# Row maxima of two tiled attentions: a ring of single banks for the looks, the maximum as a query row in the last one

**Profile.** How to read it: one execution, slowest core, us unless ns; L and a number is a source line. 1 busy time by engine, 2 the same in 40 slices (tenths; PEclk the granted TensorE clock), 3 DMA queues, 4 the chain that set the end, 5 groups by cost and what they waited for, 6 DMA issues and landing times. The chain is left out here.

```text
span 2576.1 us, 30503 instructions
## 1 busy us (share of the span) xinstructions
PE 2238.0 (87%) x12294; PEld 741.9 (29%) x12294; DVE 985.3 (38%) x1557; ACT 1612.7 (63%) x1106; POOL 453.3 (18%) x202
## 2 busy tenths in 40 slices
PE   6999997689979858888799999999999847788797
PEld 2333332244446512222211111111111112222365
DVE  5667763154421366665211011011111146666111
ACT  1999899223322214444499999999999723444433
POOL 0577657200100004555200000000000000000000
PEclk9899999889989969888899999999999967888899
DMA  1000000226641030000100000100000000000010
GB/s 39 9 5 5 5 1 0 107 105 214 208 195 41 0 66 1 1 1 1 41 3 1 25 16 1 31 10 1 1 1 1 2 9 1 1 1 1 20 33 25
DMA packets 28990, 78.95 MB, mean 31 GB/s; under 512 B 3584, under 2 KB 18832, under 8 KB 26784
## 3 DMA queue, kind: packets, MB, share of 16 engines
q1 hardware_dynamic: 15032, 30.91, 4.1%
q0 software_dynamic: 4384, 29.56, 3.3%
q10 hardware_dynamic: 9448, 16.70, 1.8%
HBM read 71.61 MB, written 5.59 MB: 30 GB/s over the span
## 5 line engine op out<-in xcount | busy, mean ns | idle before, releaser
L1613 ACT ACTIVATE crat_E<-banks 128x1536 f32<-128x1536 f32 x544 | 749.4, 1461 | 20.7 <-PE banks L1513 6.8
L1529 PE MATMUL banks<-crat_E,crat_vst 128*32 128x512 f32 x3264 | 436.2, 607 | 0.2 <-ACT crat_E L1613 0.2
L1513 PE MATMUL banks<-crat_Q,mid_arena 52*128 52x512 bf16 x1632 | 329.3, 385 | 21.3 <-ACT crat_E L1613 17.1
L1640 DVE COPY crat_vst<-all_crossV 128x96 f32<-128x96 f32 x136 | 34.2, 252 | 640.7 <-PE banks L1529 640.6
L1276 ACT ACTIVATE rotat_E<-banks 128x2048 f32<-128x2048 f32 x64 | 120.1, 1877 | 178.0 <-PE banks L1167 178.0
L427 POOL TENSOR_TENSOR dist_wsum<-dist_wsum,dist_D 128x1024 f32<-128x1024 f32 x92 | 217.3, 2362 | 8.2
L1276 ACT ACTIVATE lastat_E<-banks 128x2048 f32<-128x2048 f32 x64 | 120.1, 1877 | 146.1 <-PE banks L1167 145.9
L1318 DVE TENSOR_REDUCE rotat_mx<-banks 128x1 f32<-128x512 f32 x256 | 164.9, 686 | 101.4 <-PE banks L1146 101.4
L1318 DVE TENSOR_REDUCE lastat_mx<-banks 128x1 f32<-128x512 f32 x256 | 164.8, 686 | 98.0 <-PE banks L1146 98.0
L345 DVE TENSOR_SCALAR dist_D<-banks,dist_k 128x512 f32<-128x512 f32 x256 | 178.6, 747 | 52.0 <-PE banks L213 52.0
L1513 PEld LDWEIGHTS banks<-crat_Q,mid_arena 52*128 52x128 bf16 x1632 | 60.1, 93 | 442.5 <-ACT crat_E L1613 317.1
(11 more groups left out here) (258 smaller groups left out, 2652.5 us busy)
## 6 DMA issues: line engine op xcount, KB each, us to landing
mlp_M<-in_mask POOLq DMA_DIRECT2D x28, 800.5 KB
mid_arena<-cross_k SPq DMA_DIRECT2D x42, 204.0 KB
moe_W<-in_experts SPq DMA_DIRECT2D x16, 512.0 KB, 3.6
mid_arena<-in_rot_tables ACTq DMA_DIRECT2D x8, 1024.0 KB, 18.1
mlp_C<-in_ctx SPq DMA_DIRECT2D x17, 384.0 KB, 4.4
cross_k<-mlp_kp ACTq DMA_DIRECT2D x17, 288.0 KB, 2.4
mlp_row<-in_mask POOLq DMA_DIRECT2D x1, 3202.0 KB, 12.9
mlp_M<-in_mask POOLq DMA_DIRECT2D x1, 3202.0 KB
```

What stands on the lines that cost most here:

```text
L1513: last = pe.matmul(PS[:, 3 * (at % 2) + k, :], K[s:s + ROWS, 2 * (g % 2) + pair, c * P:(c + 1) * P], Q[s:s + ROWS, 2 * g + pair, qh * HALF ...
L1529: last = pe.matmul(PS[32 * j:32 * j + 32, 6 + ps % 2, :], vst[:, (ps * STEPS + c // 3) % 3, c % 3, j, :], E[:, at // 3 % NE, at % 3, :], s ...
L1613: act.activation(flat(E[:, at % NE, :, :]), flat(PS[:, 3 * (at % 2):3 * (at % 2) + 3, :]), ACT.Exp, scale=CROSS_SCALE).then_inc(s_e, 1)
```

**Timings so far.**

| | us |
|---|---|
| median of 3 runs | 2575.0 (2574.62 to 2585.75) |
| the profiled execution, its own time | 2577.73 |
| its span, first to last instruction | 2576.1 |
| mean granted clock of TensorE | 0.927 of 2.4 GHz |

**Reference program.**

```python
# "rot": L1 self-attention, rotated queries and keys; head width 64 before the
# repeat, and K is repeated along the last axis
xq = rope(q @ Wq); xk = rope(kv @ Wk); xv = kv @ Wv
scores = softmax(xq @ xk * scale, axis=-1)
out = (scores @ xv).transpose(0, 2, 1, 3).reshape(batch, seq_len, -1) @ Wo
# "last": attention inside the last feed-forward block, head width 8
attn = softmax(einsum('bhnd,bhmd->bhnm', q, k) / sqrt(8), axis=-1)
y = einsum('bhnm,bhmd->bhnd', attn, v) ... @ w_proj
```

**Change tried.** In both attentions a look becomes one matmul into one bank, and the two banks MX and MX+1 form a ring: look i waits until the reduction of look i-2 is done (`free`, on `s_mt`). The turned maxima take a place in the same ring. Looks run further ahead: 5 a chunk in the first pass, then 4 in every chunk, so that in a pass the looks of the next are complete after its sixth chunk; the transpose stands at the end of the seventh chunk (at the end of the eighth in pass 0), and DVE handles up to 8 or 4 looks of the pass after between the maxima and the copy to F (`lag`).

In lastat alone, the maximum goes into the query itself: K gets a row of ones in an unused row of each head's 32, F becomes the float32 query with minus the maximum in that row, the four "ones by F" matmuls go, and the split into bf16 parts goes. `mb` becomes four times as many elements in float32, and the transposes are float32. `scores` of a pass therefore waits for F before its first matmul.

The exponential stays one instruction over four banks; `s_s` and `s_e` count by two per chunk, and `scores` waits for `s_e` twice, for values that come with the same increment.

In rotop the additions move from DVE to POOL, with two buffers A. In lastop the keys are multiplied a second time into the banks 6 and 7, from which ACT makes the masked bf16 keys, not from DVE's result.

```diff
-                        dve.tensor_tensor(A[:, eo, :], flat(PS[:, 2 * eo:2 * eo + 2, :]), pre.C[:, o, eo, :], ALU.mult
+                        dve.tensor_tensor(A[:, i % 2, eo, :], flat(PS[:, 2 * eo:2 * eo + 2, :]), pre.C[:, o, eo, :], ALU.mult
-                    dve.wait_ge(s_ta, 2 * i + 2)
-                    dve.tensor_tensor(result(o), A[:, 0, :], A[:, 1, :], ALU.add).then_inc(s_sum, 1)
+                for i, o in enumerate(ORDER):
+                    pool.wait_ge(s_ta, 2 * i + 2)
+                    pool.tensor_tensor(result(o), A[:, i % 2, 0, :], A[:, i % 2, 1, :], ALU.add).then_inc(s_sum, 1)
...
-                for o in range(2):
+                for o, at in ((0, 0), (1, 2), (1, 6)):
...
-                    act.activation(Kb[:, j, :], K[:, j, :], ACT.Copy).then_inc(s_low, 1)
+                    act.activation(Kb[:, j, :], flat(PS[:, 6:8, :]), ACT.Copy, scale=rows[:, 0, j:j + 1]).then_inc(s_low, 1)
...
-                    dve.tensor_scalar(K[:, j, :], flat(PS[:, 2:4, :]), masks[:, j:j + 1], None, ALU.mult).then_inc(s_k, 1)
+                    dve.tensor_scalar(K[:, j, :], flat(PS[:, 2:4, :]), rows[:, 0, j:j + 1], rows[:, 1, j:j + 1], ALU.mult, ALU.add
+                                      ).then_inc(s_k, 1)
...
-    UNITS = 4 * NT // 2
-    SPREAD = [3, 2, 3, 2, 3, 2, 1, 0]
+    LOOKS = 4 * GROUPS * 2
+    def lag(ps):
+        return 0 if ps in (-1, 0, LAST) else 8 if ps == 1 else 4
+    def look_slot(ps, u):
+        return ps * (LOOKS + 1) + u - (u < lag(ps - 1))
+    def turn_slot(ps):
+        return (ps + 1) * (LOOKS + 1) - 1 + lag(ps)
+    def ahead(ps, c):
+        return min(5 * c if ps == 0 else 8 + LOOKS * ps + 4 * c, LOOKS * LAST)
+    def turned(ps):
+        return (ps - 1, NT - 1 if ps == 1 else NT - 2)
...
-                    pe.wait_ge(s_mt, ps * UNITS + u)
-                    for s in range(2):
-                        r = 32 * (2 * pp + s)
-                        last = pe.matmul(PS[:, MX + s, :], ...)
-                    last.then_inc(s_mu, 1)
+                def free(i):
+                    if i >= 2:
+                        pe.wait_ge(s_mt, i - 1)
+                    return MX + i % 2
+                    bank = free(look_slot(ps, u))
+                    pe.matmul(PS[:, bank, :], Qbs(ps // 2)[32 * r:32 * r + 32, q:q + P],
+                              Kbs(ps // 2)[32 * r:32 * r + 32, kh * HALF:(kh + 1) * HALF], start=True, stop=True
+                              ).then_inc(s_mu, 1)
...
+                        if at and r % 2 == 0:
+                            pe.wait_ge(s_e, 2 * at - 1 + r // 2)
+                        of = half(Qs(g), ps % 2) if pairs else F[:, ps % 2, :]
...
-                        if c == NT - 1 and ps < LAST:
+                        if ps < LAST and (ps, c) == turned(ps + 1):
                             turn(ps + 1)
...
-                    for s in range(2):
-                        r = 2 * pp + s
-                        last = dve.tensor_reduce(mx[:, kh, t, r:r + 1], PS[:, MX + s, :], AX.X, ALU.max)
-                    last.then_inc(s_mt, 1)
+                    dve.tensor_reduce(mx[:, kh, t, r:r + 1], PS[:, MX + i % 2, :], AX.X, ALU.max).then_inc(s_mt, 1)
...
                 for ps in range(PASSES):
-                    for u in range(UNITS):
+                    for u in range(lag(ps - 1), LOOKS):
                         reduce(ps, u)
-                    parts(ps)
+                    maxima(ps)
+                    for u in range(lag(ps)):
+                        reduce(ps + 1, u)
+                    rows_of(ps)
```

More of the change, by code:

```diff
@@ L1037, in _ @@
                 sp.dma_start(W[:, :], weights["last_w"]).then_inc(s_w, 16)
[L1038 removed]
+                sp.dma_start(rows[:, :, :], weights["last_rows"]).then_inc(s_w, 16)
                 sp.dma_start(wproj[:, :], weights["last_wo4"]).then_inc(s_w, 16)
@@ L1048, in _ @@
                 pe.wait_ge(s_w, 64)
-                for o in range(2):
+                for o, at in ((0, 0), (1, 2), (1, 6)):
                     for h in range(2):
-                        last = pe.matmul(PS[:, 2 * o + h, :], W[:, o * P:(o + 1) * P], half(x, h), start=True, stop=True)
+                        last = pe.matmul(PS[:, at + h, :], W[:, o * P:(o + 1) * P], half(x, h), start=True, stop=True)
                     last.then_inc(s_qk, 1)
@@ L1157, in scores @@
                 def scores(ps, c):
                     g, at = ps // 2, ps * NT + c
-                    if at:
-                        pe.wait_ge(s_e, at)
+                    if c == 0 and not pairs:
+                        pe.wait_ge(s_mt, turn_slot(ps) + 1)
                     for r in range(4):
-                        pe.matmul(PS[:, S + r, :], Ks(g)[32 * r:32 * r + 32, c * P:(c + 1) * P],
-                                  half(Qs(g), ps % 2)[32 * r:32 * r + 32, :], start=True, stop=False)
@@ L1164, in scores @@
[L1164 to L1167, removed]
-                                         start=False, stop=True)
-                    last.then_inc(s_s, 1)
+                        if at and r % 2 == 0:
+                            pe.wait_ge(s_e, 2 * at - 1 + r // 2)
+                        of = half(Qs(g), ps % 2) if pairs else F[:, ps % 2, :]
@@ new lines, in scores @@
+                        last = pe.matmul(PS[:, S + r, :], Ks(g)[32 * r:32 * r + 32, c * P:(c + 1) * P],
+                                         of[32 * r:32 * r + 32, :], start=True, stop=not pairs)
+                        if not pairs and r % 2:
+                            last.then_inc(s_s, 1)
+                    if pairs:
+                        if c == 0:
+                            pe.wait_ge(s_mt, turn_slot(ps) + 1)
+                        for r in range(4):
+                            last = pe.matmul(PS[:, S + r, :], onesb[32 * r:32 * r + 3, :], F[32 * r:32 * r + 3, ps % 2, :],
+                                             start=False, stop=True)
+                            if r % 2:
+                                last.then_inc(s_s, 1)
@@ L1211, in project @@
                         of.then_inc(s_y, 1)
-                pe.wait_ge(s_set, 3)
-                for u in range(UNITS):
-                    look(0, u)
+                pe.wait_ge(s_set, 3 if pairs else 2)
+                for at in range(LOOKS):
+                    look(at)
                 turn(0)
@@ L1219, in _ @@
                         scores(ps, c)
-                        units = range(AHEAD[c], AHEAD[c + 1]) if ps < LAST else range(0)
-                        for u in units[:(len(units) + 1) // 2]:
-                            look(ps + 1, u)
+                        first, end = LOOKS + ahead(ps, c), LOOKS + ahead(ps, c + 1)
+                        middle = (first + end + 1) // 2
+                        for at in range(first, middle):
+                            look(at)
                         if c:
@@ L1226, in _ @@
                             values(ps - 1, NT - 1)
-                        for u in units[(len(units) + 1) // 2:]:
-                            look(ps + 1, u)
+                        for at in range(middle, end):
+                            look(at)
                         if pairs and c == 1 and ps:
@@ L2145, in _layout @@
     a["last_wo4"] = wo4.reshape(P, GROUPS * P)
-    a["last_masks"] = a["last_masks"].astype(np.float32)
+    for j in range(GROUPS):
+        a["last_rows"][:, 0, j] = np.arange(P) // D8 % GROUPS == j
+        a["last_rows"][:, 1, j] = np.arange(P) % 32 == D8 * ((j + 1) % GROUPS)
+        a["last_rows"][:, 2, j] = np.arange(P) % 32 != D8 * ((j + 1) % GROUPS)
     return {k: np.ascontiguousarray(v) for k, v in a.items()}
```

108 lines of the change are left out of this document (66 added, 42 removed).

**Outcome.** The kernel now needs 2.9% less time.

The changed kernel takes 2503.5 us (median of 4 runs, 2499.9 to 2505.6), the kernel before 2575.5 (4 runs): a ratio of 0.971, 95% interval 0.968 to 0.974. The profiled execution took 2502.3 (span 2500.4) against 2577.7, so 75.4 us are to be found in the two traces; the forecast was 98.7.

What follows compares the result with a forecast made beforehand. PE's instruction order, held by DVE's reductions one pair at a time, was taken as the bound. Terms -9.8 - 9.8 + 1.2 - 61.4 - 20 + 1.1 = -98.7 took 2577.7 to 2479, at the median 2476 us; range 2440 to 2525.

Steps and rivals of the forecast that it cites:

- two prologues: Prologues of rotat and lastat: 0.69 us a single look, 9.8 us gained in each, less 1.2 for POOL's larger clearing in lastat.
- lastat's passes: Chunk falls from 3.33 to 3.11 us with four looks hidden beside it; all passes 217.4 us, gain 61.4.
- rotat's passes: Chunk stays 3.33 us, sums and a delayed join add time; later passes 35.1 for 37.7, total 271.4, gain 20.
- the rest (rotop, lastop, the clearing): Outside the passes: rotop's end +1.1 us, lastop nothing (bounds 1.2 either way), lastat's clearing by POOL +1.2.
- rivals 2 and 3: Clock stays at 0.87, about 2504 us (25%); or each reduction's wait costs a hand-off, about 2525 (8%).
- the hold: Rotat: POOL's addition delays the maxima's join some 3.6 us, DVE takes no reduction for 5.0, 3.7 show in a pass.
- the loop: Closed chain of one chunk, exponential to next exponential: 3.11 us in lastat without the ones, 3.33 in rotat.
- the term for the clock: Rotat's passes: 1.5 us added a pass because PE's clock drops to its lower level after standing several us.
- That the hold doesn't come (2445): Rotat: reductions slip to the addition's end or before it; 3.7 and 1.5 us gained in six passes, -31; 15%.
- That the clock stays at a mixture: Passes of both attentions: gaps close but clock stays 0.87, 28 us more over seven passes, about 2504; 25%.
- A hand-off for each reduction (2525): Looks cost 0.9 us in place of 0.65: +24 and +14 in lastat's and rotat's passes, +13 in prologues; 8%.
- the lower level throughout (2700): PE gets the lower clock through the passes, its work doubles and bounds them; about +125 us with prologues, slower than before; 4%.

**Why the prediction was right or wrong.**

The terms beside what the two profiled executions show (rotat and lastat by the lengths of their passes, summed; the rest is what lies outside of prologues and passes):

| term | forecast | measured |
|---|---|---|
| two prologues | -19.6 | -17.9 |
| lastat's passes | -61.4 | -51.6 |
| rotat's passes | -20 | -1.1 |
| the rest (rotop, lastop, the clearing) | +2.3 | -4.8 |
| sum | -98.7 | -75.4 |

The time lies in the range, in part by luck. The forecast's 2476 was 27.5 too low (98.7 against 75.4 in the two profiled executions), and the high end of the range stood for rivals 2 and 3. Neither of them came as described: what used up that width was chiefly rotat's missing 19 us, from the hold and the clock behind it, and 10 us in lastat, against some 7 gained in the rest.

**The prologues.** A look takes 0.69, as worked out. The 0.8 too much in each lies in the kernel before: its units were taken as 32 us (32 less 22.1 is 9.9, where the sum has 9.8), but from the first reduction to the join they took 31.2 (920.7 to 951.9, has the join).

**Lastat's passes.** The mechanism was right: single looks beside each chunk, no standing, the clock at 1.00. The size of the loop was off. It was built from the hand-off of a chunk that waited in the exponential itself, and the loop came out 0.13 a chunk longer, 1.0 a pass. Of the 0.13, 0.08 is the wait that the change moved into an instruction of its own; 0.05 stays open. The 1.0 holds in the seven later passes (27.7 for 26.7, 26.9 for 25.8, 26.0 for 25.1). Pass 0 took 35.7 for 33. Its middle chunks are the forecast's 3.6 (3.43 to 3.91), but the first two took 4.91 and 5.31 and the last took 7.07:

```profile
2112.80:2117.71 4.91, 3.94 (x15) 1.18 (x13) 3.27 (x5) 1.88 (x2) 0.00 (x0) 0.50 0.00 0
2117.71:2123.02 5.31, 4.53 (x23) 1.23 (x21) 3.29 (x6) 1.88 (x1) 0.00 (x0) 0.56 0.00 0
```

PE's clock was still at the lower level there (0.50 and 0.56). It isn't the whole of it: without the lead, with four looks, the first chunk ran at 0.50 as well and took 4.18, and the second 3.37 at 0.72.

**Rotat's passes.** This is the term that failed: 20 forecast, 1.1 measured. The hold was foreseen in its place, its cause and its length: 3.78 measured, 3.6 forecast; no reduction for 4.85, forecast 5.0; the scores 3.9 late (1055.45 in place of 1049.61 + 1.88 + 0.05 = 1051.54), forecast 3.7. Two steps failed in the passes with the hold. One is the loop again, 0.11 a chunk, or 0.07 in one with a sum (4.25 for 4.18). The other is the term for the clock, 1.5 a pass. Stretches of after, chunks six, seven and eight of the second pass, then of the third:

```profile
1009.12:1013.37 4.25, 4.19 (x37) 1.02 (x35) 4.10 (x5) 1.88 (x2) 2.31 (x2) 1.00 0.00 0
1013.37:1022.06 8.69, 5.43 (x30) 1.53 (x28) 6.11 (x11) 1.88 (x1) 2.23 (x1) 0.68 0.00 0
1022.06:1026.54 4.48, 4.48 (x36) 0.99 (x34) 2.58 (x4) 1.88 (x1) 2.53 (x1) 0.87 0.00 0
1045.36:1049.61 4.25, 4.19 (x37) 1.02 (x35) 4.09 (x5) 1.88 (x1) 2.31 (x2) 1.00 0.01 4
1049.61:1058.11 8.50, 5.22 (x30) 1.51 (x28) 6.09 (x11) 1.88 (x1) 2.23 (x1) 0.76 0.00 1
1058.11:1064.88 6.77, 6.77 (x37) 1.31 (x35) 2.58 (x4) 1.88 (x1) 4.51 (x1) 0.55 0.00 0
```

Chunk seven loses another 1.2 to the lower clock (scores 2.09 and ones 0.65, where the earlier trace rows has 1.14 and 0.40 at the upper level). In every other pass the whole of chunk eight follows at 0.55 with PE busy all the time: 6.77 in place of 4.48. So the second to the sixth pass take 36.2, 38.3, 36.5, 38.5 and 36.6 for 35.1, together 10.6 more than forecast. Why the lower level lasts longer in every other pass isn't settled. With the hold gone both losses are gone (1.00, 31.4): in these passes the lower clock came from the standing.

Pass 0 took 42.8 for 36.6, another 6.2. The forecast gave the lower clock at the start to lastat's first pass and forgot it here: the first two chunks took 5.33 and 5.97 for 3.85 each. Its last two, with hold and clock, took 14.3. The last two passes add 2.1 (33.2 for 32, 28.3 for 27.3).

**What was put at nothing, and the rest.** PE's two-step wait brings and costs nothing, shown. The clearing is 1.80 for 1.76. The +1.1 for rotop can't be told: rotat's first reduction comes at 920.7 before and 920.8 after, but at 919.8 to 923.2 in the other kernels that leave rotop as it is after, and the stretch between rotat's last exponential and lastat's first reduction, 854.6 before and 851.6 after, scatters from 850.6 to 855.6 in them. That stretch and what follows lastat (165.8 before, 163.6 after, 163.5 to 168.8 in the others) make up the -4.8; what moved them stays open.

**The rivals.** That the hold doesn't come (2445) is excluded by the join's row. That the clock stays at a mixture because single looks leave small gaps (2504) is excluded in lastat by its 1.00, although the time came out there. In rotat the clock did stay at a mixture (0.87 and 0.91), but by the hold: with it gone the same looks ran at 1.00. A hand-off for each reduction (2525) falls with four reductions in 2.61, the lower level throughout (2700) with the same windows.

**The rule on the shared port.** The forecast counted on a hold of the join alone, which has two inputs in SBUF, and on a split that then runs in its usual time. The runs show that beside POOL's addition a reduction goes on (0.187) and a scaling, which has one input in SBUF, doesn't (2.31 and 3.59). The Trainium skill (SBUF — State Buffer, Who interferes with whom) has both: it names `tensor_scalar`, copies and casts as able to take the shared pair of ports in their two-port modes, and the reduction as never contending. Which mode the scaling ran in, no row here shows.

**What to carry to other kernels.**

Ask of a stage that gets faster where its small closing instruction now falls: here a join of 16 numbers moved from the end of a POOL addition to its start, and 0.7 us became 3.8 on DVE and some 5.9 in the pass. Move the whole chain to where POOL is idle; changing the form of one instruction or cutting the addition in two only handed the hold to the next. And where an instruction closes a loop, look at which of its waits it carries itself: the one that ends last should be among them.

**What the runs showed that was not expected.**

- An exponential with two waits ahead of it carries the one written first; the other stands in an instruction of its own. With a count by two it carries none. If the wait that ends last isn't the one carried, a chunk here is 0.05 to 0.08 us longer.
- A hold by POOL's addition is passed from one DVE instruction to the next, and a scaling with one SBUF input is held too (2.31, 3.59 for 0.20).
- Looks that run ahead have a price where the lead is built up: 6.0 us in lastat's first pass and 4.4 in rotat's.
- After a standing of PE (2.99 us) the lower clock lasted through a whole chunk in which PE was busy all the time (6.77 us at 0.55), in every other pass.
